# Reordering the first two batches of an adapter kernel: sums and splits on VectorE, loads, and the first group of matmuls

### What does this kernel compute?

```python
def L0(x, weight, adapter_ids):            # x: (8, 256, 1024)
    w = weight[adapter_ids]                # one 1024 x 1024 matrix of 16 for each batch
    return einsum('bij,bkj->bik', x, w)

def L1(x, language_ids, W, Wr, A, B):
    base = einsum('btd,od->bto', x, W)     # W: 1024 x 1024, the same for all batches
    logits = einsum('btd,ed->bte', x, Wr) + 5.0 * one_hot(language_ids, 8)[:, None, :]
    topw, topi = top_k(logits, 2)
    gates = sum(one_hot(topi, 8) * softmax(topw)[..., None], axis=-2)
    h = einsum('btd,erd->bter', x, A)      # 8 experts of rank 16
    return base + 2.0 * einsum('bter,bte,eor->bto', h, gates, B)

y = x + L0(x, weight, itok_B_1_14)
out = y + L1(y, itok_B_0_7, W, Wr, A, B)   # all float32
```

### What was edited?

It touches the setup and batches 0 and 1. The products and sums of the kernel stay the same, and one small copy on ScalarE is added.

- Loads: all 16 half rows of batch 0 are issued ahead of the eight loads of W. The four loads of x for batch 0 are issued two and two, with the added copy (which brings ScalarE's table load) between them.
- Batch 0, stage 1, VectorE: between the sum of y for block `o` and the split of that y stands other work (a half row's split, a sum T1, or the first sum T3).
- Batch 0, stage 2, TensorE: the float32 products with B12 come first, for all four `k`, then those with B11; one group of A22·B21 is moved ahead of the last `k` of A12. On VectorE the sum T3 gets a function of its own, and the split of b_lora comes after the first gates.
- Batch 1: T3's rounding on ScalarE moves to batch 0, T1's to stage 1 of batch 1; T2's split comes ahead of y's; on VectorE the gates of the first tokens come ahead of all eight splits of T4 and T1.

```diff
@@ -130,6 +130,7 @@
         w_in = [sem(f"w_in{k}") for k in range(K)]
         b_in = sem("b_in")
         zeros_set = sem("zeros_set")
+        table_in = sem("table_in")
         consts = sem("consts")
         bias_done = sem("bias_done")
         w_diag = sem("w_diag")
@@ -237,6 +238,11 @@
             return 1 - h if op == T4 else h
+        def load_first_x(engine, i):
+            ks = slice(i * K // XP, (i + 1) * K // XP)
+            engine.dma_start(x_raw[:, ks, :], xT[0, :, ks, :]).then_inc(x_in[i], 16)
         S_AT = {S1: (1, 1), S2: (0, 0), S3: (0, 1), S4: (1, 0)}
@@ -298,14 +304,10 @@
             for i in range(2):
                 at = slice(i * HK // 2, (i + 1) * HK // 2)
                 sp.dma_start(a_raw[:, 0, 1, at], w_adapt[a_id, 0, :, at]).then_inc(first_in[i], 16)
-            for m in range(1, 10):
+            for m in range(1, 2 * OT):
                 load_a(0, a_id, m)
             sp.dma_start(lang_sb[:], lang_ids).then_inc(lang_in, 16)
-            for m in range(10, 2 * OT, 2):
-                load_w((m - 10) // 2)
-                load_a(0, a_id, m)
-                load_a(0, a_id, m + 1)
-            for k in range(3, K):
+            for k in range(K):
                 load_w(k)
             a_id = adapter(1)
             load_b()
@@ -439,7 +441,7 @@
             def stage1(b):
                 for o in range(OT):
                     if b == 0:
-                        for m in (2 * o + RING + 2, 2 * o + RING + 3):
+                        for m in (2 * o + RING + 3, 2 * o + RING + 4):
                             if m < 2 * OT:
                                 high_a(b, m)
                         high_y(b, o)
@@ -449,13 +451,13 @@
                     m = 2 * o + 4
                     if RING <= m < 2 * OT:
                         high_a(b, m)
+                    if b == PLAIN and o >= KC:
+                        high_t(T2, o - KC)
                     high_y(b, o)
                     if RING <= m < 2 * OT:
                         high_a(b, m + 1)
                     if b == PLAIN:
-                        high_t(T3 if o < KC else T2, o % KC)
-                        if o >= KC:
-                            high_t(T4, o - KC)
+                        high_t(T1 if o < KC else T4, o % KC)
             def stage2_first():
                 high_a21(0)
@@ -467,6 +469,8 @@
                 for m in range(RING):
                     high_a(1, m)
                 high_x(1, XP - 1)
+                for k in range(KC):
+                    high_t(T3, k)
                 weight_of_second(0, 0)
                 high_hgT(0, 0)
                 weight_of_second(0, 1)
@@ -483,10 +487,10 @@
                 for s in (S2, S3, S1, S4):
                     high_s(b, s)
                 if b == PLAIN:
-                    for k in range(KC):
-                        high_t(T1, k)
+                    weight_of_second(b, 0)
                 snapshot(b, "u2", 0)
-                weight_of_second(b, 0)
+                if b > PLAIN:
+                    weight_of_second(b, 0)
                 snapshot(b, "u2", 1)
                 if more:
                     high_a(b + 1, 0)
@@ -512,15 +516,18 @@
                 if more:
                     high_x(b + 1, S4)
+            for i in range(XP // 2):
+                load_first_x(act, i)
+            act.wait_ge(zeros_set, 1)
+            nc.scalar.copy(e2[:], out_sb[:, 0, 0:1]).then_inc(table_in, 1)
+            for i in range(XP // 2, XP):
+                load_first_x(act, i)
+            act.wait_ge(table_in, 1)
             for i in range(XP):
-                ks = slice(i * K // XP, (i + 1) * K // XP)
-                act.dma_start(x_raw[:, ks, :], xT[0, :, ks, :]).then_inc(x_in[i], 16)
-            high_x(0, 0)
-            high_x(0, 1)
-            high_a(0, ASIS)
-            high_x(0, 2)
-            high_x(0, 3)
-            for m in range(ASIS + 1, RING + 2):
+                high_x(0, i)
+            for m in range(ASIS, RING + 3):
                 high_a(0, m)
             for b in range(NB):
                 stage1(b)
@@ -585,12 +592,16 @@
                 nc.vector.tensor_tensor(w_raw[T1][:, k, 1, :], w_raw[B12][:, k, 1, :], w_raw[B11][:, k, 1, :],
                                         ALU.subtract).then_inc(t_sum[T1 - T1], 1)
-            def sums_t(k):
+            def sum_t3(k):
                 dve.wait_ge(half_done, 2 * OT)
                 dve.wait_ge(w_diag, diagonals(k + KC))
-                b12, b21, b22, t1, t2, t3 = (w_raw[op][:, k, 1, :] for op in (B12, B21, B22, T1, T2, T3))
-                nc.vector.tensor_tensor(t3, b22, b12, ALU.subtract).then_inc(t_sum[T3 - T1], 1)
+                nc.vector.tensor_tensor(w_raw[T3][:, k, 1, :], w_raw[B22][:, k, 1, :], w_raw[B12][:, k, 1, :],
+                                        ALU.subtract).then_inc(t_sum[T3 - T1], 1)
+            def sums_t(k):
+                b21, b22, t1, t2 = (w_raw[op][:, k, 1, :] for op in (B21, B22, T1, T2))
                 dve.wait_ge(t_sum[T1 - T1], k + 1)
                 nc.vector.tensor_tensor(t2, b22, t1, ALU.subtract).then_inc(t_sum[T2 - T1], 1)
                 dve.wait_ge(t_sum[T2 - T1], k + 1)
@@ -697,22 +708,32 @@
             def stage1(b):
                 for o in range(OT):
                     if b == 0:
-                        for m in (2 * o + RING + 2, 2 * o + RING + 3):
-                            if m < 2 * OT:
-                                low_a(b, m)
+                        m = 2 * o + RING + 2
+                        if m < 2 * OT:
+                            low_a(b, m)
+                        sum_y(b, o)
+                        if m < 2 * OT:
+                            low_a(b, m + 1)
+                        if KC - 1 <= o < 2 * KC - 1:
+                            sum_t1(o - KC + 1)
+                        elif o == OT - 1:
+                            sum_t3(0)
+                        low_y(b, o)
+                        if o == 2:
+                            language_bias()
+                        if KC - 1 <= o < 2 * KC - 1:
+                            low_w(o - KC + 1)
+                        continue
                     sum_y(b, o)
-                    if b > 0:
-                        for m in (2 * o + 4, 2 * o + 5):
-                            if RING <= m < 2 * OT:
-                                low_a(b, m)
+                    for m in (2 * o + 4, 2 * o + 5):
+                        if RING <= m < 2 * OT:
+                            low_a(b, m)
+                    if b == PLAIN and o > KC:
+                        low_t(T2, o - KC)
                     low_y(b, o)
-                    if b == 0 and o == 2:
-                        language_bias()
-                    if b == 0 and o >= KC - 1 and o < 2 * KC - 1:
-                        sum_t1(o - KC + 1)
-                        low_w(o - KC + 1)
-                    if b == PLAIN:
+                    if b == PLAIN and o <= KC:
                         low_t(T3 if o < KC else T2, o % KC)
             def stage2_first():
@@ -720,20 +741,20 @@
                 low_w(KC)
                 low_a21(0)
                 for k in range(1, KC):
+                    sum_t3(k)
                     sums_t(k)
                     low_w(k + KC)
-                low_b()
                 for i in range(XP - 1):
                     low_x(1, i)
                 gates(0, 0)
-                low_a(1, 0)
-                low_a(1, 1)
+                low_b()
                 low_hgT(0, 0)
                 gates(0, 1)
+                low_a(1, 0)
+                low_hgT(0, 1)
+                low_a(1, 1)
                 low_x(1, XP - 1)
-                low_a(1, 2)
-                low_hgT(0, 1)
-                for m in range(3, RING):
+                for m in range(2, RING):
                     low_a(1, m)
             def stage2(b):
@@ -741,13 +762,11 @@
                 sums_of_y(b)
                 for s in (S2, S3, S1, S4):
                     low_s(b, s)
-                if b == PLAIN:
-                    for k in range(KC):
-                        low_t(T4, k)
                 gates(b, 0)
                 if b == PLAIN:
-                    for k in range(KC):
-                        low_t(T1, k)
+                    for op in (T4, T1):
+                        for k in range(KC):
+                            low_t(op, k)
                 if more:
                     for m in range(4):
                         low_a(b + 1, m)
@@ -768,12 +787,9 @@
                     finish(b, piece)
             nc.vector.memset(out_sb[:, 0, 0:TOK], 0.0).then_inc(zeros_set, 1)
-            low_x(0, 0)
-            low_x(0, 1)
-            low_a(0, ASIS)
-            low_x(0, 2)
-            low_x(0, 3)
-            for m in range(ASIS + 1, RING + 2):
+            for i in range(XP):
+                low_x(0, i)
+            for m in range(ASIS, RING + 2):
                 low_a(0, m)
             for b in range(NB):
                 stage1(b)
```

(21 more changed lines are left out.)

### Where does the old version spend its time?

One profiled execution on the slowest core, in us unless ns is written; L12 is line 12 of the kernel. 1 busy time (PEld: TensorE's weight loads), 2 busy tenths in 40 slices (PEclk: granted clock), 3 DMA queues, 4 the chain that ended last, 5 costly groups with the idle time before them and its releaser, 6 DMA issues.

```text
span 410.7 us, 7377 instructions
## 1 busy us (share of the span) xinstructions
PE 399.6 (97%) x2718; PEld 374.5 (91%) x2718; DVE 290.2 (71%) x733; ACT 176.4 (43%) x377; POOL 6.4 (2%) x17
## 2 busy tenths in 40 slices
PE   7999989999899999999999999999999999999996
PEld 3998889999898999889998899989999899988996
DVE  1877985789947786587765877577865787658733
ACT  3746614577414364244523436153541545334320
POOL 0130000000000000000000000000000000000000
PEclk9999999999999999999999999999999999999999
DMA  7994302853028530573307622195304842064002
GB/s 233 392 386 172 104 2 81 261 173 103 2 69 266 178 105 2 151 242 120 104 0 242 216 89 73 42 276 195 105 0 136 248 131 102 3 219 140 0 2 102
DMA packets 31715, 56.08 MB, mean 137 GB/s; under 512 B 3648, under 2 KB 8128, under 8 KB 31680
## 3 DMA queue, kind: packets, MB, share of 16 engines
q1 hardware_dynamic: 31104, 54.58, 41.0%
q10 hardware_dynamic: 576, 1.05, 0.8%
HBM read 47.22 MB, written 8.39 MB: 135 GB/s over the span
## 4 chain that ended last, share of the span: by engine, by line
PE 76%; DVE 11%; SPq 4%; issue 3%; DMA 3%; ACT 2%; DVEq 0%; ACTq 0%
PE ps L894 34%; PE ps L820 22%; PE ps L822 11%; PE ps L852 6%; DVE w_hl L536 4%; PE ps L832 2%; DMA early_raw<-w_adapt 2%; SPq L272 2%; DMA a_raw<-w_adapt 1%; DVE w_raw L585 1%; DVE x_raw L554 1%; DVE s_hl L536 1%; DVE a_hl L536 1%; PE ps L817 1%; ACT a_hl L375 1%
## 5 line engine op out<-in xcount | busy, mean ns | idle before, releaser
L820 PE MATMUL ps<-x_hl,a_hl 128*128 128x512 f32 x384 | 134.0, 395 | 0.0
L822 PE MATMUL ps<-x_hl,a_hl 128*128 128x256 f32 x464 | 129.3, 279 | 0.0
L536 DVE TENSOR_TENSOR a_hl<-a_raw,a_hl 128x512 fp32r<-128x512 f32 x116 | 77.7, 687 | 27.2 <-ACT a_hl L375 27.2
L894 PE MATMUL ps<-w_hl,s_hl 128*128 128x290 f32 x672 | 94.1, 298 | 1.9 <-ACT out_sb L421 1.9
L894 PEld LDWEIGHTS ps<-w_hl,s_hl 128*128 128x128 f32 x672 | 91.2, 189 | 2.7 <-issue 2.0
L822 PEld LDWEIGHTS ps<-x_hl,a_hl 128*128 128x128 f32 x464 | 87.5, 189 | 0.0
L820 PEld LDWEIGHTS ps<-x_hl,a_hl 128*128 128x128 f32 x384 | 72.0, 188 | 16.9 <-issue 0.2
L375 ACT CAST a_hl<-a_raw 128x512 fp32r<-128x512 f32 x116 | 68.5, 618 | 17.3 <-DMA a_raw<-w_adapt 16.8
L894 PE MATMUL ps<-w_hl,y_hl 128*128 128x290 f32 x504 | 70.5, 298 | 0.0
L894 PEld LDWEIGHTS ps<-w_hl,y_hl 128*128 128x128 f32 x504 | 68.2, 189 | 0.3
L421 ACT COPY out_sb<-ps 128x290 f32<-128x290 f32 x56 | 22.3, 401 | 42.9 <-PE ps L894 42.9
(11 more groups left out here) (73 smaller groups left out, 371.7 us busy)
## 6 DMA issues: line engine op xcount, KB each, us to landing
a_raw<-w_adapt SPq DMA_DIRECT2D x117, 256.0 KB, 3.4
x_raw<-xT SPq DMA_DIRECT2D x28, 256.0 KB, 4.1
out<-out_sb SPq DMA_DIRECT2D x16, 384.0 KB, 4.0
early_raw<-w_adapt SPq DMA_DIRECT2D x10, 256.0 KB, 5.9
w_raw<-w_res SPq DMA_DIRECT2D x8, 290.0 KB, 6.2
out<-out_sb SPq DMA_DIRECT2D x16, 128.0 KB, 3.6
w_raw<-w_res SPq DMA_DIRECT2D x8, 162.0 KB, 6.0
x_raw<-xT ACTq DMA_DIRECT2D x4, 256.0 KB, 4.1
```

What stands on the lines that cost most here:

```text
L536: return nc.vector.tensor_tensor(to, raw, high.bitcast(F32), ALU.subtract)
L820: nc.tensor.matmul(bank, a_h, x_hl[:, k, :, :].rearrange("p h n -> p (h n)"), start=(k == 0), stop=False)
L822: last = nc.tensor.matmul(bank[:, 0:TOK], a_l, x_hl[:, k, 0, :], start=False, stop=(k == K - 1))
L894: last = nc.tensor.matmul(ps[:, bank + run, 0:Q], y[:, yl, k, :], w_hl[op][:, k, half_of(op, h), run * Q:(run + 1) * Q], start=(start and ...
```

### How long did it take before?

| | before |
|---|---|
| time, median of 3 | 413.42 us |
| the profiled execution's own time | 412.44 us |
| its span | 410.7 us |
| TensorE matmul busy | 399.6 us (97%) |
| TensorE weight load busy | 374.5 us (91%) |
| VectorE busy | 290.2 us (71%) |
| ScalarE busy | 176.4 us (43%) |
| GpSimd busy | 6.4 us (2%) |
| granted TensorE clock | 1.0 in the whole span |
| DMA, mean | 137 GB/s; 56.08 MB |
| chain of waits | TensorE 76%, VectorE 11%, SyncE's queue 4%, issue 3%, DMA 3%, ScalarE 2% |

### What happened to the run time?

Change in run time: -1.1%.

The changed kernel takes 408.2 us (median of 4 runs, 407.09 to 409.19), beside 413.18 us for the kernel before (4 runs, 412.29 to 413.94): a ratio of 0.989, 95% interval 0.9865 to 0.9915, or 3.5 to 5.6 us less. Beside the experiments, in two later series, the kernel before had medians of 412.34 us (7 runs, 411.69 to 413.80; beside the first four experiments) and 412.33 us (14 runs, 410.68 to 415.02; beside the last two).

What follows compares the result with a forecast made beforehand. TensorE was taken to set the pace nearly everywhere, with holes where VectorE is late. Batch 0's 4 us plus batch 1's 1.4 us, less 0.3 us at batch 0's gates, took 413.4 us to 408.3 us; range 406.5 to 411.3 us.

Steps and rivals of the forecast that it cites:

- VectorE's last split of W would come at about 49 us: Batch 0: with VectorE's idle time filled, its last split of W ends at about 49 us instead of 53.8.
- the eight gaps between a sum of y and its split: Batch 0, stage 1: VectorE idles for ScalarE's rounding of y, 0.47 us at wider blocks, somewhat less at narrow ones.
- waits on half rows: Batch 0, VectorE: two or three small waits for a half row's rounding and one of about 1.2 us.
- reaching its last group of A12 at about 50 us: Batch 0, stage 2: TensorE works without a pause, gets there at about 50 us and becomes the limit.
- 4 us from batch 0: Batch 0: the gain from VectorE's earlier last split of W, taken as 4 us.
- 0.3 at the gates: Batch 0, gates: some 0.3 us of the gain expected to be lost again.
- its own count of the matmuls missing between 45 and 55 us: Batch 0, TensorE: 54 matmuls ran where 78 had room; 24 missing at 0.128 us each, 3.1 us.
- Batch 1: 1.4 us, by T2's splits in the gaps: Batch 1, VectorE: T2's splits fill gaps, so the sums of y for Strassen begin about 1.4 us earlier.
- the hole at the second gates: Batch 1, TensorE: the hole of 108 to 112 us, 18 matmuls where 31 fit, shrinks only by 1.4 us.
- x in two groups: about 0: Batch 0, loads: loading x in two groups is worth about 0.
- The feared other side: Later W and T3's early rounding make VectorE and the gates wait 6 us: about 414.5 us; chance of slower 0.04.
- The sum: 5.1 us, and 408.3 us: Whole kernel: 5.4 us from batches 0 and 1, some 0.3 lost at gates, so 413.4 - 5.1 = 408.3 us.

Runs made afterwards that it cites:

- the first four experiments: The changed kernel with one part put back each: VectorE's steps, loads, TensorE's order, batch 1; 407.53, 407.47, 407.35 and 408.73 us.
- the last two: The changed kernel with all of stage 1 of batch 0 put back, without and with TensorE's order put back too: 409.91 and 410.63 us.
- run 54: Not a follow-up run but a count: TensorE had run 54 matmuls from 45 to 55 us in the kernel before, which took 413.18 us.

### Why was the prediction right in its time, and where its terms were off?

The main cause of the measured 5 us: in batch 0, TensorE no longer waits for VectorE's last splits of W. The last one ended at 53.8 us before and at 48.3 us after, and TensorE, which had stood still before two groups and run 54 matmuls from 45 to 55 us, ran 79 there; that is 3.3 us by the trace. With the whole of stage 1 of batch 0 put back (VectorE's and ScalarE's order, loads, x in one group), the last split came at 53.7 us again, TensorE's stops came back, batch 0 became 2.4 us longer and the kernel was only 2.4 us faster than the kernel before beside it, where the whole change gives 5.0. Batch 1 gave another 1.1 us.

- **VectorE's last split of W would come at about 49 us, some 5 us earlier, by filled gaps and by half rows no longer late.** It came at 48.3 us. The prediction gave the larger share to the eight gaps between a sum of y and its split (0.36 to 0.47 us each, 3.3 us) and the rest to waits on half rows. With those gaps put back alone the split came 2.4 us later against TensorE; with the loads put back alone it came 3.2 us later. The loads bring that much because a half row that lands late does not only delay its own split: ScalarE rounds it ahead of y, so the rounding of y is late too, and VectorE waited up to 1.72 us for y with the old loads. ScalarE's new order probably adds to it, as it asks for the half rows one further ahead (the old loads with its old order and the rest of the change were not tried); in the kernel before the late half row cost one wait of 1.16 us, as the prediction had read.
- **From there on TensorE would be the limit, reaching its last group of A12 at about 50 us; 4 us from batch 0, less 0.3 at the gates.** TensorE did become the limit: VectorE was idle for 3.19 us before the first gates, waiting for it. This is the mis-sized term. TensorE reaches the last group at 45.80 + 42 x 0.137 = 51.5 us, since 290-column matmuls come every 0.137 us (78 in 10.66 us). So batch 0 gave 3.3 us instead of 3.7. The prediction gave no working for its 50 us, and its own count of the matmuls missing between 45 and 55 us, 3.1 us, was nearer (24 were missing; 25 more ran). Nothing was lost at the gates: from TensorE's first matmul behind those 78 to its first one of batch 1 it is 6.24 us before and 6.14 us after. The Trainium skill, TensorE: Matmul & The Clock Gate, section on the back-to-back issue gap, gives N/2.4 + 2.5 ns for a matmul by itself, an estimate of 0.123 us for 290 columns, and says that in a stream with weight loads both set the spacing. The measured 0.137 us, with a weight load of 189 ns for each matmul, lies above that estimate.
- **Batch 1: 1.4 us, by T2's splits in the gaps, by which the hole at the second gates would shrink.** It was 1.1 us, and the hole did not shrink: TensorE's wait for the snapshot was 1.52 us before and 1.53 us after. VectorE had begun its Strassen sums 2.95 us after TensorE began stage 2 of batch 1 (the prediction had called it a good 2 us), and now begins them 1.86 us after. From there it works without a pause and comes to the second gates 16.8 us later, before and after, so what it saves ahead of the sums moves the end of the hole. What went on TensorE's side is another stop, a small one for an earlier snapshot of ScalarE (0.34 us of idle time shown at 101.31 us; the stretch of matmuls around it, 95.57 to 103.02 us, takes 7.45 us before and 6.45 after). TensorE so came to the hole about as much sooner as the hole ended sooner, and the hole kept its size. Little more was to be had from gaps, since the last sum of y (85.78 us) now starts only 0.2 us after TensorE's stage 1 ends (85.58 us). With batch 1 put back alone the kernel took 408.7 us, 1.2 to 1.4 us more than three kernels of its series with other parts put back. Whether T2's place is what saves it, apart from the rest of batch 1's reordering, was not tried.
- **x in two groups: about 0.** Stage 1 of batch 0, from TensorE's first product with a half row on, takes 23.6 us in each of the five kernels with two groups and 23.9, 23.9 and 24.2 us in the three with one: at least 0.2 us, together with the order of the first splits, which came and went with it.
- **The feared other side, W later and T3's rounding ahead of the first exponential.** Both happened and neither cost anything. ScalarE waited 1.97 us for W's first part (GpSimd adds to it once it has landed) and VectorE 1.30 us for a half row behind it, and VectorE was still 3 us early at the end; T3's rounding ended at 51.4 us, and the exponential was not wanted before 53.7 us.
- **The sum: 5.1 us, and 408.3 us.** The medians say 5.0 us and 408.2 us, the two traces' batches 0 and 1 say 4.4 us, which is inside the interval of 3.5 to 5.6 us. Both terms were sized a little high, so that the time was met more closely than its terms were, which is in part luck: the medians' 5.0 us are themselves known only to about 1 us.

What the prediction did not see at all is that the change does one thing twice. Counted from TensorE's first matmul of stage 2, TensorE in its new order comes to the last group of A12 after 20.06 us without a stop (0.8 us sooner in the old order, which lacks the six matmuls of A22 ahead of it), and VectorE's last split came after 22.15 us before the change: VectorE needed about 2.1 us to be in time (2.9 with TensorE's old order), and the change brings 5.3. With VectorE's steps left out the split still came after 19.15 us, and with the loads left out after 20.02 us, which is just in time (0.3 us lost in batch 0). Either could be left out: the kernel took 407.5 us without the one and 407.5 us without the other. TensorE's new order was not needed either: with it alone put back the kernel took 407.35 us, and batch 0 the same 34.13 us. It is worth something only where VectorE is late, as six matmuls to run while the last split is awaited: 0.4 us by the traces with stage 1 of batch 0 put back too, 0.8 us with the late half row's jitter between those two executions taken out.

### What carries over to other kernels?

Of a chain that runs late, find out how late it is before adding up what can be taken off it: the gain stops when the other engine becomes the limit, here after about 2.1 of the 5.3 us that VectorE gained, and the idle time that appears on the formerly late engine (3.19 us, released by TensorE) is the measure of what was too much. Putting parts back one at a time from such a change finds each of them nearly worthless; only putting them back together shows that one was needed. Count the times from an event on the engine that waits: in absolute times the two parts looked equal here (2.7 and 2.6 us), counted from TensorE they are 2.4 and 3.2 us, and the second leaves no slack. Where two engines hand each piece of work to each other in order, as ScalarE and VectorE do here, a late load costs everything queued behind it on the first engine, so the loads that the hand-over meets first come first.

### What did the runs show of the hardware?

- After a hole of 1.77 us in batch 1, the granted clock fell to a mean of 0.68 from 108 to 112 us in the kernel with TensorE's order put back; the engine had run a full stretch from 100 to 104 us before (32 matmuls in 4 us). 0.68 lies between the levels of 1.2 and 2.4 GHz (0.5 and 1.0), so TensorE spent part of the stretch at the lower one: in windows of 1 us the clock is 1.00 up to 107 us, 0.58 to 108, 0.50 to 109 and to 110, 0.72 to 111, and 1.00 again after that. The changed kernel has the same hole, 1.53 us long, at a clock of 1.00 throughout. Windows and timeline of the kernel with TensorE's order put back:

```profile
104.00:108.00 4.00, 2.23 (x14) 2.02 (x13) 3.66 (x18) 2.44 (x6) 0.00 (x0) 0.89 0.00 0
108.00:112.00 4.00, 4.00 (x24) 3.98 (x23) 0.81 (x2) 0.30 (x2) 0.00 (x0) 0.68 0.00 0
```

```profile
106.80 2.93 PE L910 MATMUL ps<-w_hl,s_hl 128*128 128x290 f32 x12 [1.77 <-ACT out_sb L423]
```

  The same 12 matmuls take 1.85 us in the changed kernel. That execution's batch 1 was 1.8 us longer (52.33 against 50.55 us), which is more than batch 1's whole part of the change (1.1 us), and it took 409.46 us where the kernel's other four took 407.24 to 407.65 us: in this execution the hole cost more than its own length. Why the clock fell here and not behind the changed kernel's hole is open.
- VectorE's two-input operations can be longer while GpSimd works: a sum T1 of 580 columns took 1.02 us at 22.58 us, where GpSimd added a diagonal from 22.52 us on, and 0.74 us at 24.74 us. The Trainium skill, GPSIMD Engine Reference, section on the key points, says that GpSimd shares its SBUF interfaces with VectorE, with contention where a VectorE instruction has two inputs in SBUF; this trace agrees, with 0.3 us for one such meeting. It does not happen to VectorE at each: a sum T1 that began at 27.01 us, 0.17 us ahead of GpSimd's addition, took 0.75 us, and there the addition took 0.91 us instead of 0.46 (times on GpSimd are rough).
